# Key spreads ahead of the carried product, and one round more, in the chased edge stages of a four-layer graph network

### Which function is being tuned?

```python
h = relu(layernorm(x));  x = x + rel_gnn(h)          # REL:   8 relation weights, segment sum over dst
h = relu(layernorm(x));  x = x + attention_gnn(h)    # ATT:   4 heads, sums over src
h = relu(layernorm(x));  x = x + sage2(h)            # SAGE0, SAGE1: two mean-aggregating layers
h = relu(layernorm(x));  x = x + gcn(h)              # GCN

def _sage_mean(x, src, dst, W_self, W_neigh, bias, n):
    s = jax.ops.segment_sum(x[src], dst, num_segments=n)
    cnt = jax.ops.segment_sum(jnp.ones(src.shape[0]), dst, num_segments=n)
    return x @ W_self.T + (s / jnp.maximum(cnt, 1.0)[:, None]) @ W_neigh.T + bias
```

### What does the change do?

In the chased phases `take_turned`, `take_sums`, `take_messages`, `same_keys`, `park`, `products` and the segment sums work one round later than before. TensorE's iteration is rearranged: before it did, for each tile, both segment products and the weight product, and then all transposes and key spreads of the next round together; now each tile has own segment product, weight product, one transpose, one key spread, carried product. REL and ATT stay as they were.

```diff
         def extra(phase):
-            return 1 if phase == REL else 0
+            return 1
...
                 x = extra(phase)
-                stages = [(take_turned, 2)]
+                stages = [(take_turned, 3 if phase in CHASED else 2)]
...
+                def spread_key(r, j):
+                    if j == 0:
+                        pe.wait_ge(slots_ready.sem, slots_ready.after(r, phase * ROUNDS))
+                        pe.wait_ge(eq_ready.sem, eq_ready.before(r, 1, f))
+                    last = spread((0, 1), r, j, bank[2][:, j * P:(j + 1) * P])
+                    if j == TPR - 1:
+                        last.then_inc(keys_spread.sem, 1)
+
+                def turn_row(r, j):
+                    b = r.mod(2)
+                    if j == 0:
+                        if phase == SAGE1:
+                            pe.wait_ge(gathered[b].sem, gathered[b].after(r.div(2), parity_first(phase, b)))
+                        else:
+                            pe.wait_ge(h_ready.sem, h_ready.after(r, normalised_before(phase)))
+                        pe.wait_ge(ht_ready.sem, ht_ready.before(r, 1, f))
+                    rows = got[:, b, j, 0:D] if phase == SAGE1 else e_h[:, b, j, :]
+                    last = nc.tensor.transpose(bank[0][:, j * P:(j + 1) * P], rows, ident[:, :])
+                    if j == TPR - 1:
+                        last.then_inc(turned.sem, 1)
+
+                def own_sums(r, j):
+                    b = r.mod(2)
+                    if j == 0:
+                        pe.wait_ge(eq_ready.sem, eq_ready.after(r, f))
+                        pe.wait_ge(msg_ready.sem, msg_ready.after(r, f))
+                    pe.wait_ge(seg_out.sem, seg_out.after(r, f, j + 1 - 2))
+                    nc.tensor.matmul(bank[4 + j % 2][:, 0:W], lhsT=eq[:, b, j, 0, :], rhs=msg[:, b, j, :],
+                                     start=True, stop=False)
+
+                def carried_sums(r, j):
+                    b = r.mod(2)
+                    pe.wait_ge(seg_out.sem, seg_out.after(r, f, j))
+                    carried = psum_out[:, b, j - 1, :] if j else psum_out[:, 1 - b, TPR - 1, :]
+                    nc.tensor.matmul(bank[4 + j % 2][:, 0:W], lhsT=eq[:, b, j, 1, :], rhs=carried,
+                                     start=False, stop=True).then_inc(seg_done.sem, 1)
...
                 for j in range(TPR):
-                    parts += [(lambda r, j=j: segment_sums(r, j), 3 + x), (lambda r, j=j: products(r, j), 2 + x)]
+                    if phase == REL:
+                        parts += [(lambda r, j=j: segment_sums(r, j), 3 + x), (lambda r, j=j: products(r, j), 2 + x)]
+                    else:
+                        parts += [(lambda r, j=j: own_sums(r, j), 4), (lambda r, j=j: products(r, j), 3),
+                                  (lambda r, j=j: turn_row(r, j), 2), (lambda r, j=j: spread_key(r, j), 2),
+                                  (lambda r, j=j: carried_sums(r, j), 4)]
...
                 else:
-                    stages = parts + [(turn_rows, 1), (spread_keys, 1)]
+                    stages = parts
                 run_steps(pe, stages, ROUNDS, 2)
...
                 elif phase == GCN:
-                    stages = [(arrive, 1), (scales, 1), (same_keys, 2), (park, 3)]
+                    stages = [(arrive, 1), (scales, 1), (same_keys, 3), (park, 4)]
                 else:
-                    stages = [(arrive, 1), (same_keys, 2), (park, 3)]
+                    stages = [(arrive, 1), (same_keys, 3), (park, 4)]
```

### What did one profiled run look like?

The page is one execution under the profiler, slowest core; times in us unless marked ns, Lnnn a source line. Parts: engine busy times, 40 slices in busy tenths (PEclk is TensorE's granted clock), DMA queues, the critical chain, the costliest instruction groups (busy, mean ns, idle before and its releaser), DMA issues.

```text
span 4064.2 us, 84472 instructions
## 1 busy us (share of the span) xinstructions
PE 2743.2 (67%) x19718; PEld 2364.7 (58%) x19718; DVE 2510.3 (62%) x12048; ACT 2010.9 (49%) x5491; POOL 2681.2 (66%) x2671
## 2 busy tenths in 40 slices
PE   3799998995555555550018876658887775666777
PEld 3799997884444444440017764547776664555776
DVE  4677776994333333337864458764459884445887
ACT  1233337993333333330117677744456564555776
POOL 2777763447888888874457767757777755555775
PEclk9899999997777777775559999879999998899999
DMA  7322226882333333338962249862259992112998
GB/s 284 113 92 97 92 87 208 279 276 56 44 44 44 44 44 45 44 41 272 307 225 52 51 147 288 269 213 52 51 183 329 312 317 54 36 36 74 279 280 261
DMA packets 404681, 611.78 MB, mean 151 GB/s; under 512 B 61207, under 2 KB 190310, under 8 KB 403326
## 3 DMA queue, kind: packets, MB, share of 16 engines
q1 hardware_dynamic: 309876, 475.46, 36.3%
q0 software_dynamic: 90944, 133.85, 15.4%
q10 hardware_dynamic: 3786, 1.65, 0.2%
HBM read 371.35 MB, written 250.97 MB: 153 GB/s over the span
## 4 chain that ended last, share of the span: by engine, by line
POOL 17%; issue 14%; PE 8%; DVE 6%; DMA 6%; ACT 2%; POOLq 1%; DVEq 1%; SPq 0%; ACTq 0%
POOL sums L701 10%; POOL got L657 4%; PE bank L1103 3%; DMA sums<-got,sidx 2%; PE bank L1099 2%; DMA got<-rows,gidx 2%; DVE out_stats L1545 2%; POOL got L696 2%; DVE n_t L1636 2%; PE bank L1087 1%; POOL sidx L693 1%; ACT out_sd L987 1%; DVE out_mv L1552 1%; PE bank L1039 1%; ACT e_h L811 0%
## 5 line engine op out<-in xcount | busy, mean ns | idle before, releaser
L657 POOL DMA_INDIRECT got<-rows,gidx x588 | 600.4, 1021 | 327.7 <-issue 171.5
L701 POOL DMA_INDIRECT sums<-got,sidx x588 | 601.7, 1023 | 266.0 <-issue 139.9
L938 ACT ACTIVATE n_h<-ring 128x128 f32<-128x128 f32 x1176 | 482.3, 482 | 53.7 <-DMA ring<-rows 27.2
L848 ACT ACTIVATE psum_out<-bank 128x132 f32<-128x132 f32 x784 | 219.5, 280 | 539.9 <-PE bank L1103 537.5
L1201 PE MATMUL bank<-ring,ident 128*128 128x128 f32 x2352 | 465.1, 280 | 0.0
L751 POOL TENSOR_TENSOR ring<-n_t,ring 128x512 f32<-128x512 f32 x196 | 248.7, 1269 | 312.6 <-DMA rows<-ring 189.1
L1099 PE MATMUL bank<-msg,eq 128*128 128x132 f32 x1568 | 336.4, 297 | 133.4 <-ACT msg L833 82.2
L1084 PE MATMUL bank<-parked 128*128 128x128 f32 x3136 | 384.9, 276 | 10.1 <-DVE parked L1430 10.1
L1084 PEld LDWEIGHTS bank<-parked 128*128 128x128 f32 x3136 | 368.3, 193 | 11.5 <-issue 8.6
L1103 PE MATMUL bank<-psum_out,eq 128*128 128x132 f32 x1568 | 359.3, 312 | 12.9 <-ACT psum_out L848 10.1
L1201 PEld LDWEIGHTS bank<-ring,ident 128*128 128x128 f32 x2352 | 367.1, 197 | 0.0
(11 more groups left out here) (173 smaller groups left out, 7505.4 us busy)
## 6 DMA issues: line engine op xcount, KB each, us to landing
ring<-sums SPq DMA_DIRECT2D x392, 264.0 KB
ring<-rows SPq DMA_DIRECT2D x392, 264.0 KB, 4.6
rows<-ring SPq DMA_DIRECT2D x294, 264.0 KB
attsums<-parked SPq DMA_DIRECT2D x49, 528.0 KB
ring<-attsums SPq DMA_DIRECT2D x98, 264.0 KB
rowsg<-ring SPq DMA_DIRECT2D x98, 264.0 KB
ring<-rowsg SPq DMA_DIRECT2D x98, 264.0 KB
sums<-parked SPq DMA_DIRECT2D x10, 2574.0 KB
```

The costliest lines, as they stand in the source:

```text
L657: pool.indirect_dma_start(out=got[:, b, j, 0:width], out_offset=None, in_=table[:, :], in_offset=bass.IndirectOffsetOnAxis(ap=gidx[:, b, j ...
L701: pool.indirect_dma_start(out=sums[:, :], out_offset=bass.IndirectOffsetOnAxis(ap=sidx[:, b, j:j + 1], axis=0), in_=got[:, b, j, :], in_of ...
L848: nc.scalar.activation(psum_out[:, b, j, :], bank[4 + j % 2][:, 0:W], ACT.Copy)\
L938: last = nc.scalar.activation(n_h[:, b, k, :], xr[:, k, 0:D], ACT.Relu, bias=xr[:, k, COL_C:COL_C + 1], scale=xr[:, k, COL_A:COL_A + 1])
```

### What were the times without the change?

| what | value |
|---|---|
| median of 3 runs | 4060.48 us (4054.61 to 4069.94) |
| profiled execution, its span | 4065.95 us, 4064.2 us |
| busy share PE, PEld, DVE, ACT, POOL | 67%, 58%, 62%, 49%, 66% |
| first and last gather start in SAGE0 | 2109.3 and 2368.5 us |
| the same in GCN | 3362.7 and 3717.7 us |
| mean granted TensorE clock, SAGE0 / SAGE1 / GCN edge stage | 0.96 / 0.97 / 0.91 |

### Faster or slower?

Change in run time: +15.4%.

The changed kernel took 4688.42 us (median of 8 runs) against 4062.37 us before on the same chip: ratio 1.154, 95% interval 1.152 to 1.156. The time lies 8 us above the top of the forecast range (4680 us); the direction and most of the size were forecast. The profiled execution has a span of 4688.7 us.

What follows compares the result with a forecast made beforehand. GpSimd's gathers were taken to decide most in SAGE0, SAGE1 and GCN. From 4060 us, +335 (SAGE1), +40 (clock), +68 (SAGE0) and +60 (GCN) gave about 4560 us, range 4430 to 4680.

Steps and rivals of the forecast that it cites:

- SAGE1 is hit hardest: SAGE1: gathers of neighbouring rounds no longer overlap; a round takes 12.1 us instead of 5.2, +335 us over 49 rounds.
- the forecast chain: SAGE1 round: gathers 4.9, landing 1.8, index copy and comparison 1.6, TensorE to fourth transpose, 0.8 to next gather; 12.1 us.
- the account of SAGE1: SAGE1: gather r+2 needs round r's transposes, which now need gather r+1 landed; 12.1 us a round, +335 us.
- SAGE0: two rounds in 13.4 us, +68 us.: SAGE0: same wait ahead of first sums and normalisation; 13.4 us per two rounds, 6.7 a round against 5.3, +68 us.
- In GCN comparison and spread add about 1.5 us: GCN: comparison and spread lengthen a loop of 6.7 to 7.3 us by about 1.5 us, +55 to 70 us.
- The sum: Whole kernel: 4060 + 335 + 40 + 68 + 60, about 4560 us.
- VectorE stands in order behind the arrival: Chased stages: the comparison waits behind the newest gather's arrival; transposes 1 to 3 and carried products queue behind the spread.
- The way to the other side: If the comparison always came early enough, GCN reaches 5.3 us a round, 2.0 us less; 3965 us in all; faster 0.04.
- REL and the node stages as before: REL and the node stages: no change in time.
- The term for the clock: SAGE1: perhaps +40 us more if the emptier TensorE is granted less clock.

### Why was the prediction right in direction and most of its size, and where it missed?

The forecast was 4560 us, range 4430 to 4680; the changed kernel took 4688.4 us.

The main cause of the 626 us: the first key spread of an iteration was put ahead of the carried products. It waits for VectorE's comparison of the round before, because both use one PSUM bank, and everything behind the spread on TensorE inherits that wait. Moving only the key spreads to the head of TensorE's iteration in the old kernel, nothing else, took 4359.3 us against 4060.5. Keeping the deeper pipeline but putting transposes and spreads back in blocks at the end of the iteration took the changed kernel from 4688.4 to 4187.7 us.

What holds the comparison back differs by stage. VectorE does it behind the parking of the sums of the round before and behind an index copy that needs the newest gather landed. In SAGE1 the landing came last: the index copy started 5.3 to 7.4 us after the parking had ended, in each of 43 rounds. In GCN the parking came last: in 43 rounds the copy followed it within 0.1 us, mostly 4.7 us after the last gather instruction had ended. In SAGE0 the two came nearly together. So in GCN the loop runs from the sums over their parking, comparison and spread to the next sums.

- **"SAGE1 is hit hardest, gathers of neighbouring rounds no longer overlap, 12.1 us a round, +335 us and perhaps 40 for the clock."** Right, 18 us too low. The gathers took 393.5 us more, at 13.3 us a round, and one round on the timeline was the forecast chain: gathers 4.9, landing 1.8, copy and comparison 1.5, TensorE until the fourth transpose 4.6, next gather 0.8 us. Only TensorE's part was sized low (3.0 us). With 90 small products into an unread bank put ahead of the wait each round, the granted clock was 0.98 instead of 0.73 and the round was 11.9 us. With the transposes moved ahead of the spread, SAGE1 fell from 649.8 to 380.6 us.
- **What the account of SAGE1 left out:** the added round costs there even with the spreads behind all products. With the transposes at the end of the iteration and one round later the gathers took 366.7 us instead of 256.3; with the transposes at the head of the iteration they took 267.7 us. In the changed kernel this is contained in the chain that was summed, so it did not spoil the number.
- **"SAGE0: two rounds in 13.4 us, +68 us."** Right where the clock stayed up, and 23 us too low in all: at a granted clock of 1.00 two rounds took 13.3 us from gather to gather of one buffer, but in some rounds the clock fell (0.72 in a window of 18 us) and they took 8.3 to 9.5 us each. The mean round is 7.2 us, at a mean clock of 0.86 against 0.96 before. The spreads at the head of the old kernel's iteration gave 6.8 us at a clock of 0.97, the forecast size.
- **"In GCN comparison and spread add about 1.5 us to a loop of 6.7 to 7.3 us: +55 to 70 us."** This is the step that failed, by the clock that it left out. GCN took 122.9 us more, 9.8 us a round instead of 7.3. The sum gave the clock 40 us in SAGE1 and nothing in GCN. There the granted clock fell from 0.89 to 0.66. In a round of the trace, the way from the last sum over comparison and spread to the next sum grew by 1.26 us, near the forecast 1.5; but the three steps from tile to tile that follow took 4.46 us instead of 2.59, with a granted clock of 0.50 (1.2 GHz) in the slow steps and 1.00 (2.4 GHz) in the fast one. Before its first product of a round TensorE now stood idle for 3.5 us where it had stood 1.5 to 2.0 us in the rounds looked at. From the last product of a round to the first of the next it is 3.5 us as it was (3.1 to 3.7 us before): the transposes and spreads had run in that gap, and now stand among the products. With 50 small products into an unread bank put into that wait each round, the clock was 0.96, the round 8.0 us and GCN's gathers 392.5 us, +37.5 us over before. Of the 122.9 us, then, 85 went with the clock; the other 37.5 are less than the 55 to 70 that the sum had given to the wait, perhaps because 0.96 is above the clock of before. The Trainium skill, "TensorE: Matmul & The Clock Gate", section "What's actually happening", says that the gate goes by how busy TensorE has been recently; the trace agrees, 0.66 with the wait empty and 0.96 with it filled.
- **"VectorE stands in order behind the arrival, and what follows on TensorE queues behind the spread."** Right in SAGE1, and one of two nearly equal waits in SAGE0: setting the comparison one iteration earlier, with TensorE's order as it was, took 318 us off SAGE1's gathers and 79 us off SAGE0's, and 396 us off the kernel. In GCN it took nothing off, as the arrival was not what VectorE waited for. The Trainium skill, "PSUM — Partial Sum Buffer", section "Engine vs sequencer instructions", calls VectorE's queue strictly first in, first out and says that matmuls start in program order. The traces agree: in SAGE1 VectorE started a comparison at 3111.75, behind an index copy that waited for a gather, although its keys had been spread by 3104.04; and TensorE waited 6.67 us before a spread of 0.37 us while the transposes behind it had their data.
- **The way to the other side, "the extra round would bring GCN to 5.3 us a round".** Nothing of it showed: with the added round kept and the transposes and spreads at the end of the iteration, GCN's gathers took 368.5 us against 355.0 before, 7.5 us a round.
- **REL and the node stages as before.** Nearly: 17 of the 624.5 us of span lie outside the three stretches of gathers, spread over the hand-overs between stages.

The range ended 8 us too low, and the sum was some 125 us short: 63 us in GCN, 23 in SAGE0, 18 in SAGE1, 17 outside the gathers, the rest in roundings and in the start of 4060. The term for the clock, 40 us and for SAGE1 alone, is the one that was too small: products put into TensorE's waits in SAGE1 and GCN gave back 151 us.

### What carries over to other kernels?

Before an instruction is moved forward in an in-order engine, follow its own wait to the end: here a spread of 0.37 us brought a wait for a comparison and, through VectorE's order, for a DMA landing in SAGE1 and for the parking of a whole round of sums in GCN, to everything behind it. One more round of depth gained nothing here by itself: with transposes and spreads back at the end of the iteration SAGE0 took 256.0 us for 259.2 and GCN 368.5 for 355.0, and SAGE1, whose transposes free the gather buffer, took 366.7 for 256.3. When a change lengthens a wait of TensorE inside a loop, or takes out work that ran in it, price the products after the wait at the lower clock as well.

### What did the runs show that was not expected?

Useless work made the kernel faster. 50 or 90 products of 128 x 128 in bf16 per round, into a bank that nobody reads, raised the granted clock from 0.66 to 0.96 in GCN and from 0.73 to 0.98 in SAGE1, and the changed kernel went from 4688.4 to 4537.5 us. It stays 12% above the kernel before, since the waits themselves remain.

The lower clock also weighs unequally on the two orders. In GCN a step from tile to tile was 1.84 us with transposes and spreads among the products and 1.31 us without them (spreads at the head of the old iteration); at the higher clock the two orders took 0.95 and 0.87 us. In the first two steps of that GCN round of the changed kernel, at the lower clock, TensorE was busy all the time (2.60 of 2.60 us), in the last one, at the higher clock, 0.90 of 1.00 us.

Left open: with the comparison set one iteration earlier GCN stayed at 9.8 us a round at a granted clock of 0.74, against 0.66 in the changed kernel. How its loss divides there between the wait for the buffer and the clock was not measured.
